# A two-layer convolution kernel: GpSimd takes over one in four of layer 0's lower-half subtractions, and half the statistics loads of image 1 move

## The chip, the cores and the metric

The kernel runs on one core of one Trainium2 chip. The metric is the device time of the whole kernel in microseconds (us); smaller is better. Before the change the median of three runs is 3040.13 us (3039.94 to 3044.93). Engines are named PE (matrix multiply), DVE (VectorE), ACT (ScalarE), POOL (GpSimd) and SP (SyncE, which here only issues DMAs).

## What is computed

Eight images of 8 channels by 1024 by 1024 pixels pass through two layers. Each layer is: group-normalise over 4 groups of 2 channels, convolve 3 by 3 with bias, add the layer's input.

```python
def _gn(v, G=4, eps=1e-5):
    g = v.reshape(B_, G, C_ // G, H_, W_)
    m = mean(g, axis=(2, 3, 4)); s = var(g, axis=(2, 3, 4))
    return (g - m) / sqrt(s + eps)

x = x + conv3x3(_gn(x), L0_weight) + L0_bias
x = x + conv3x3(_gn(x), L1_weight) + L1_bias
```

So layer 0 of an image needs the mean and variance of the whole image first, and layer 1 needs those of layer 0's whole output.

## The kernel before, in words

An image is laid out as 65 **groups** (g = 0 to 64) of 128 partitions by two lanes of 513 values. A group is a set of input rows. A layer of an image is 64 **steps**, or tasks; step t of layer 0 convolves groups t and t+1 and gives 128 by 1024 outputs. Layer 1 walks the image backwards, from step 63 to step 0. The whole program is 1024 tasks, numbered n. Image 0's layer 0 comes first (tasks 0 to 63), then ten tasks of image 1's layer 0; from then on layer 1 of image b-1 and layer 0 of image b alternate (54 pairs), followed by ten tasks of layer 1 alone (the tail of y) and ten of the next image's layer 0 (the head of x). The last 64 tasks are layer 1 of image 7.

The multiplies run in float16 with each value split into an upper and a lower half. The upper half of a group is `factor * group` rounded to float16, made by ACT (L428); the lower half is `factor * group - upper`, made by DVE in one SCALAR_TENSOR_TENSOR (L773, `split_low`). PE multiplies both halves (L534, 48 matmuls a task). Layer 1 also needs one column beside each group, copied by POOL (L842, semaphore `sided`), and takes the group's last column away for a rim computation (L846).

Around one task the engines do the following, each in its own program order, and each issues in order, so that a wait holds up everything behind it on that engine:

- SP issues the loads. Groups of x and y go into `ins`, a ring of 4 buffers (INS). A load waits until the buffer's previous group has its lower half (`low_done`). The **chunks**, 64 per image, are a second read of x for the statistics alone; they go into free places of `y_cache`, a ring of 4, and wait for `chunk_done` of DVE. The function `schedule` sets the task at which each chunk is loaded and read.
- POOL, after task n: issues the store of task n's output (L857, waits for the output), then `take_rim` for task n+2 (L842 and L846, layer 1), then `pad` for task n+4 (L827, waits for the landing of that group, adds a constant to its edge; layer 0 only).
- ACT, after task n: writes the output out of PSUM (L461, `evacuate`), then makes the upper half for task n+3 (`LOOK` = 3, L428). The half buffers are a ring of 6 (SPLITS).
- DVE, after task n: statistics of layer 0's output (L785, two BATCH_NORM_STATS2), statistics of the chunks due (L608, two each), the lower half for task n+3, and in some tasks a piece of the chain that turns sums into factors (L623 to L743).

`SEAM` is 32. Steps of layer 0 below it store their output y in memory through `outs`, a ring of 4; from it on the output stays in `y_cache`, and nothing is stored. Layer 1 then reads its first 32 groups from the cache, and the rest by loads into `ins`. Before the main part, 64 chunks of image 0 are read alone, which takes about the first 90 us.

## Time and profile before

| | us |
|---|---|
| median of three runs | 3040.13 |
| profiled execution, its own time | 3044.61 |
| its span in the trace | 3042.8 |
| PE busy | 2767.5 |
| DVE busy | 2671.8 |
| ACT busy | 2308.7 |
| POOL busy | 866.6 |

The profiled execution is one of its own, and 4.48 us above the median; sums below are made against its 3044.61. No engine is busy all the time, and each stage of the program has its own limit, so the stages are read one by one. A task ends with one ACT write out of PSUM (L461), so the stages below are cut at the ends of these writes. A window row gives the busy time of PE, PE's weight loads, DVE, ACT and POOL in this order, then the granted clock of PE, the share of time that the 16 DMA engines were busy, and their rate. The stages of the first images are 109 to 244 us (tasks 1 to 31, layer 0 of image 0 below the seam), 244 to 357 (tasks 32 to 63), 357 to 395 (head of image 1), then for image 1: 395 to 520 (pairs 0 to 21), 520 to 572 (pairs 22 to 31), 572 to 693 (pairs 32 to 53), 693 to 726 (tail of y), 726 to 753 (head of image 2). Images 2 to 7 repeat these, and image 7 has no chunks to read for a next one.

### The profile page before, as it was taken

Reading aid. Unit: us, or ns where it says so; the run is one execution under the profiler, and the core shown is the slowest. Engines: PE = TensorE matmul, PEld = TensorE weight load, DVE = VectorE, ACT = ScalarE, POOL = GpSimd, SP = SyncE. Lnnn points to the kernel's source line nnn. Section 1 sums busy time; section 2 is a strip of 40 time slices with the busy share of each in tenths; the row PEclk is TensorE's granted clock in tenths of the full one; section 3 lists DMA queues with packets and bytes.
Section 4 is the critical chain, followed back from the end, with each engine's and each line's share of the span. In section 5 each row is a group of like instructions: output and inputs, shape, how many; then the busy total and the mean of one; then the engine's idle time right before and its main releaser. Section 6 shows DMA issues by size and latency. Waiting matters only on the chain.

```text
span 3042.8 us, 112915 instructions
## 1 busy us (share of the span) xinstructions
PE 2767.5 (91%) x50080; PEld 1719.7 (57%) x50080; DVE 2671.8 (88%) x3640; ACT 2308.7 (76%) x2098; POOL 866.6 (28%) x2364
## 2 busy tenths in 40 slices
PE   0577899999999999999999999999999999999998
PEld 0233565656565575545655565555655557779766
DVE  8999999998999889988999989999899988777653
ACT  0356677887787877877888778878788778888787
POOL 0111223224332333223332233322332233332332
PEclk9999999999999999999999999999999999999999
DMA  9899699999999999999999999999999999879768
GB/s 392 336 414 350 208 347 413 366 389 349 399 403 384 365 351 416 381 390 340 381 416 373 398 336 394 412 369 373 356 411 392 384 355 326 307 252 307 273 257 335
DMA packets 301401, 1095.43 MB, mean 360 GB/s; under 512 B 34160, under 2 KB 34416, under 8 KB 300912
## 3 DMA queue, kind: packets, MB, share of 16 engines
q1 hardware_dynamic: 187904, 680.09, 60.8%
q0 software_dynamic: 112000, 407.42, 33.1%
q8 instruction: 393, 6.44, 0.8%
q10 hardware_dynamic: 1008, 0.69, 0.1%
q14 instruction: 96, 0.79, 0.1%
HBM read 680.70 MB, written 407.37 MB: 358 GB/s over the span
## 4 chain that ended last, share of the span: by engine, by line
DMA 34%; PE 33%; DVE 23%; ACT 5%; POOL 2%; issue 2%; SPq 0%; ACTq 0%; DVEq 0%; POOLq 0%
PE conv L534 32%; DMA ins<-x 31%; DVE split L773 10%; DVE x_moments L608 6%; DVE y_moments L785 4%; ACT split L428 4%; POOL ins L827 2%; DMA y<-outs 1%; DMA ins<-y 1%; ACT outs L461 1%; DMA y_cache<-x_rows 1%; DVE mv_y L629 1%; DVE mv_x L623 0%; SPq L354 0%; PE stat L506 0%
## 5 line engine op out<-in xcount | busy, mean ns | idle before, releaser
L534 PE MATMUL conv<-split,w_high 64*64 64x512 f16 x32768 | 2244.5, 380 | 139.3 <-POOL split L842 76.7
L534 PEld LDWEIGHTS conv<-split,w_high 64*64 64x64 f16 x32768 | 1120.5, 107 | 840.9 <-issue 124.3
L534 PE MATMUL conv<-split,w_low 64*64 64x512 f16 x16384 | 1300.4, 378 | 0.0
L428 ACT ACTIVATE split<-ins,factor 128x1026 f16<-128x1026 f32 (+1 forms) x784 | 896.1, 1144 | 474.1 <-POOL ins L827 400.9
L773 DVE SCALAR_TENSOR_TENSOR split<-ins,factor,split 128x1026 f16<-128x1026 f32 (+1 forms) x784 | 1001.1, 1279 | 264.0 <-ACT split L428 250.9
L461 ACT ACTIVATE outs<-conv,shift,undo 128x1024 f32<-128x1024 f32 x760 | 910.7, 1198 | 165.5 <-PE conv L534 142.8
L534 PEld LDWEIGHTS conv<-split,w_low 64*64 64x64 f16 x16384 | 577.7, 107 | 327.3 <-issue 7.0
L608 DVE BATCH_NORM_STATS2 x_moments<-y_cache 128x6 f32<-128x512 f32 x940 | 595.2, 680 | 8.1 <-DMA y_cache<-x_rows 7.8
L827 POOL TENSOR_TENSOR ins<-ins,pads 128x4 f32<-128x4 f32 x520 | 210.0, 404 | 1135.7 <-DMA ins<-x 1058.5
L857 POOL DMA_DIRECT2D out<-outs x512 | 289.3, 565 | 600.6 <-ACT outs L461 583.1
L773 DVE SCALAR_TENSOR_TENSOR split<-y_cache,factor,split 128x1024 f16<-128x1024 f32 x256 | 324.7, 1271 | 41.0 <-ACT split L428 41.0
L461 ACT ACTIVATE y_cache<-conv,shift,undo 128x1024 f32<-128x1024 f32 x256 | 306.2, 1196 | 59.2 <-PE conv L534 59.1
L785 DVE BATCH_NORM_STATS2 y_moments<-outs 128x6 f32<-128x512 f32 x512 | 328.0, 683 | 16.1 <-ACT outs L461 14.6
L785 DVE BATCH_NORM_STATS2 y_moments<-y_cache 128x6 f32<-128x512 f32 x512 | 327.5, 681 | 12.1 <-ACT y_cache L461 11.5
L428 ACT ACTIVATE split<-y_cache,factor 128x1024 f16<-128x1024 f32 x256 | 290.4, 1138 | 7.2 <-DVE undo L705 7.2
L857 POOL DMA_DIRECT2D y<-outs x256 | 140.2, 548 | 359.1 <-ACT outs L461 358.5
L842 POOL COPY split<-pad_split 128x4 f16<-128x4 f16 x520 | 124.5, 239 | 0.2
L846 POOL COPY rim<-split 128x4 f16<-128x4 f16 x520 | 120.4, 232 | 4.7 <-DVE split L773 2.8
L493 PE MATMUL stat<-mv_x,ones_sb 128*128 128x4 f32 x16 | 3.3, 274 | 93.9 <-DVE mv_x L623 93.9
L493 PEld LDWEIGHTS stat<-mv_x,ones_sb 128*128 128x128 f32 x16 | 2.6, 203 | 96.8 <-issue 95.2
L608 DVE BATCH_NORM_STATS2 x_moments<-ins 128x6 f32<-128x512 f32 x84 | 53.7, 681 | 0.0
L506 PE MATMUL stat<-own,band_sb 64*64 64x1 f32 x384 | 20.6, 204 | 28.4 <-DVE own L694 28.4
(70 smaller groups left out, 312.1 us busy)
## 6 DMA issues: line engine op xcount, KB each, us to landing
ins<-x SPq DMA_DIRECT2D x520, 513.0 KB, 7.5
out<-outs POOLq DMA_DIRECT2D x512, 512.0 KB, 7.2
y_cache<-x_rows SPq DMA_DIRECT2D x470, 512.0 KB, 9.4
y<-outs POOLq DMA_DIRECT2D x256, 512.0 KB, 7.9
ins<-y SPq DMA_DIRECT2D x256, 512.0 KB, 6.6
ins<-x_rows SPq DMA_DIRECT2D x42, 512.0 KB, 6.9
y_end<-y_cache POOLq DMA_DIRECT2D x8, 512.0 KB, 6.8
ins<-y_end SPq DMA_DIRECT2D x8, 256.0 KB, 5.4
```

The costliest lines, as they stand in the source:

```text
L428: nc.scalar.activation(half_of(l, b, g, 0), source(l, b, g), ACT.Identity, scale=factor[:, l, b % 2:b % 2 + 1]).then_inc(high_done[l], 1)
L461: nc.scalar.activation(to, conv[:, n % 2, :, :], ACT.Identity, scale=scale, bias=shift[:, l, b % 2, 0:1]).then_inc(evac_done, 1)
L506: last = pe.matmul(stat[lane * HALF:(lane + 1) * HALF, l, 8 + col:9 + col], band_sb[0:HALF, of, n // 2, n % 2, :], own[0:HALF, OWN_AM, l:l ...
L534: last = pe.matmul(conv[lane * HALF:(lane + 1) * HALF, n % 2, h, :], weights[l][ks, b % 2, of, dg, dn, :], split[ks, slot, half, lane, dn: ...
L608: last = nc.vector.bn_stats(x_moments[:, at:at + 6], buffer[:, lane, :])
L629: link(nc.vector.bn_aggr(mv_y[:, :], y_moments[:, :]))
L773: nc.vector.scalar_tensor_tensor(half_of(l, b, g, 1), source(l, b, g), factor[:, l, b % 2:b % 2 + 1], half_of(l, b, g, 0), ALU.mult, ALU.s ...
L785: last = nc.vector.bn_stats(y_moments[:, at:at + 6], src)
L827: padding = nc.gpsimd.tensor_tensor(ends, ends, pads[:, b % 2, 4 * variant:4 * variant + 4].rearrange("p (l e) -> p l e", l=LANES), ALU.add)
L842: nc.gpsimd.tensor_copy(split[:, slot, :, :, 0], pad_split[:, k.image % 2, :, :]).then_inc(sided, 1)
L846: nc.gpsimd.tensor_copy(rim[:, :, :, g, 0], split[:, slot, :, :, PAIRS]).then_inc(rim_taken, 1)
L857: pool.dma_start(to, outs[:, m % OUTS, :, :]).then_inc(stored[m % OUTS], 16)
```

## The change

Four things change.

- A list `shared` names groups of layer 0 whose lower half POOL makes instead of DVE. In image 0 these are the odd groups from 5 to 31 (14) and the groups above 32 that 3 does not divide (21); in images 1 to 7 they are the groups 6, 10, ... 62 (15 each). That is 35 + 105 = 140 of 520.
- For a shared group ACT, behind the upper half, also writes `factor * group` in float32 over the group itself, in its `ins` buffer (semaphore `scaled`). POOL then subtracts the upper half from it (`low_shared`). In POOL's program order this stands behind the padding of task n+4.
- The second chunk of a task moves from tasks 0 to 13 to tasks 32 to 45. There are 64 chunks as before.
- The side column of layer 1 (L842 before) is taken out of `take_rim` and is made for task n+3 instead of n+2, ahead of the padding.

```diff
--- before.py
+++ after.py
@@ -75,7 +75,8 @@
         tasks.append(Task(0, 0, t))
     index = 0
     for t in range(T - 14):
-        for _ in range(2 if t < CHUNKS - T + 14 else 1):
+        for _ in range(2 if seam <= t < seam + CHUNKS - T + 14 else 1):
             put(chunks, t, (1, index))
             index += 1
     assert index == CHUNKS
@@ -199,6 +200,11 @@
         for item in chain_at[n]:
             if item[:2] == ("F", 1):
                 finished.update(dict.fromkeys(item[2], max(finished.values()) + 1))
+    shared = [place(0, b, g) for b in range(B) for g in range(4, T + 1)
+              if (g % 4 == 2 if b else g % 2 if g <= SEAM else g % 3)]
 
 
     def transfers(k):
@@ -281,6 +287,8 @@
         padded = sem("padded")
         high_done = [sem(f"high_done{l}") for l in range(2)]
         low_done = [sem(f"low_done{l}") for l in range(2)]
+        scaled = sem("scaled")
+        low_shared = sem("low_shared")
         sided = sem("sided")
         rim_taken = sem("rim_taken")
         rim_padded = sem("rim_padded")
@@ -323,6 +331,15 @@
             k = Load("chunk", image, index)
             return loaded_into(k), loaded[load_at[k] % INS], 16 * transfers(k)
 
+        def lower_half(layer, image, g):
+            at = place(layer, image, g)
+            if layer:
+                return low_done[1], at + 1
+            if at in shared:
+                return low_shared, shared.index(at) + 1
+            return low_done[0], at + 1 - sum(i <= at for i in shared)
         def source(layer, image, g):
             if cached(layer, g):
                 return y_cache[:, cache_slot(image, g - 1 - SEAM), :, :]
@@ -363,7 +380,7 @@
                         sp.wait_ge(chunk_done, CHUNKS * before.image + before.index + 1)
                     else:
                         l = "xy".index(before.kind)
-                        sp.wait_ge(low_done[l], place(l, before.image, before.index) + 1)
+                        sp.wait_ge(*lower_half(l, before.image, before.index))
                 to, signal = loaded_into(k), loaded[i % INS]
                 if k.kind == "x":
                     sp.dma_start(to, x[k.image, k.index, :, :, :]).then_inc(signal, 16)
@@ -427,6 +444,10 @@
                             act.wait_ge(rim_taken, place(*before) + 1)
                     nc.scalar.activation(half_of(l, b, g, 0), source(l, b, g), ACT.Identity,
                                          scale=factor[:, l, b % 2:b % 2 + 1]).then_inc(high_done[l], 1)
+                    if l == 0 and at in shared:
+                        nc.scalar.activation(source(0, b, g), source(0, b, g), ACT.Identity,
+                                             scale=factor[:, 0, b % 2:b % 2 + 1]).then_inc(scaled, 1)
 
             def evacuate(n, k):
                 l, b, t = k
@@ -526,7 +547,7 @@
                             if l == 1:
                                 pe.wait_ge(sided, place(l, b, g) + 1)
                         if g in new and part == 2:
-                            pe.wait_ge(low_done[l], place(l, b, g) + 1)
+                            pe.wait_ge(*lower_half(l, b, g))
                         for dn in range(2):
                             for h, lane in TILES:
                                 of = int(l == 1 and t == 0 and (h, lane) == (0, 0))
@@ -769,6 +790,8 @@
             def split_low(k):
                 l, b = k.layer, k.image
                 for g in new_groups(k):
+                    if l == 0 and place(0, b, g) in shared:
+                        continue
                     dve.wait_ge(high_done[l], place(l, b, g) + 1)
                     nc.vector.scalar_tensor_tensor(
                         half_of(l, b, g, 1), source(l, b, g), factor[:, l, b % 2:b % 2 + 1], half_of(l, b, g, 0),
@@ -832,14 +855,27 @@
                         padding = nc.gpsimd.tensor_scalar(row, row, pads[:, b % 2, 11 + variant:12 + variant], None, ALU.add)
                     padding.then_inc(padded, 1)
 
-            def take_rim(k):
+            def split_low(k):
+                for g in new_groups(k):
+                    at = place(0, k.image, g)
+                    if at in shared:
+                        pool.wait_ge(scaled, shared.index(at) + 1)
+                        nc.gpsimd.tensor_tensor(half_of(0, k.image, g, 1), source(0, k.image, g),
+                                                half_of(0, k.image, g, 0), ALU.subtract).then_inc(low_shared, 1)
+            def side(k):
 
                 if k.step == T - 1:
                     pool.wait_ge(params_ready[1], k.image + 1)
                 for g in new_groups(k):
+                    slot = half_at[1, k.image, g] % SPLITS
+                    pool.wait_ge(high_done[1], place(1, k.image, g) + 1)
+                    nc.gpsimd.tensor_copy(split[:, slot, :, :, 0], pad_split[:, k.image % 2, :, :]).then_inc(sided, 1)
+            def take_rim(k):
+                for g in new_groups(k):
                     at, slot = place(1, k.image, g), half_at[1, k.image, g] % SPLITS
-                    pool.wait_ge(high_done[1], at + 1)
-                    nc.gpsimd.tensor_copy(split[:, slot, :, :, 0], pad_split[:, k.image % 2, :, :]).then_inc(sided, 1)
                     pool.wait_ge(low_done[1], at + 1)
                     if g == T and k.image > 0:
                         pool.wait_ge(rim_conv, k.image)
@@ -867,8 +903,12 @@
                 store(n, k)
                 if n + 2 < len(tasks) and tasks[n + 2].layer == 1:
                     take_rim(tasks[n + 2])
+                if n + LOOK < len(tasks) and tasks[n + LOOK].layer == 1:
+                    side(tasks[n + LOOK])
                 if n + LOOK + 1 < len(tasks) and tasks[n + LOOK + 1].layer == 0:
                     pad(tasks[n + LOOK + 1])
+                if n + LOOK < len(tasks) and tasks[n + LOOK].layer == 0:
+                    split_low(tasks[n + LOOK])
 
             for s in range(OUTS):
                 pool.wait_ge(stored[s], 16 * len(range(s, len(stores), OUTS)))
```

In DVE's program order, task 13 of image 0 and the next read as follows before. L785 are the statistics of the output, L608 those of a chunk (x4 is two chunks, x2 one), L773 the lower half.

```order
L785 BN_STATS y_moments<-outs 128x6 x2
L608 BN_STATS x_moments<-y_cache 128x6 x4
L773 SCALAR_TENSOR_TENSOR split<-ins,factor,split 128x1026
L785 BN_STATS y_moments<-outs 128x6 x2
L608 BN_STATS x_moments<-y_cache 128x6 x2
L773 SCALAR_TENSOR_TENSOR split<-ins,factor,split 128x1026
```

Two tasks at about the same place after the change (L808, L629 and L796 are the same three lines):

```order
L808 BN_STATS y_moments<-outs 128x6 x2
L629 BN_STATS x_moments<-y_cache 128x6 x2
L808 BN_STATS y_moments<-outs 128x6 x2
L629 BN_STATS x_moments<-y_cache 128x6 x2
L796 SCALAR_TENSOR_TENSOR split<-ins,factor,split 128x1026
```

The second chunk of a task has gone from below the seam, and every second lower half too.

In POOL's program order, in the alternating part of an image below the seam, before:

```order
L857 DMA out<-outs 128x1024
L842 COPY split<-pad_split 128x4
L846 COPY rim<-split 128x4
L857 DMA y<-outs 128x1024
L827 TENSOR_TENSOR ins<-ins,pads 128x2x2
```

And after, at a pair whose layer-0 group is shared (L893 is the store, L882 the rim copy, L863 the subtraction, L873 the side column, L850 the padding):

```order
L893 DMA out<-outs 128x1024
L882 COPY rim<-split 128x4
L863 TENSOR_TENSOR split<-ins,split 128x1026
L893 DMA y<-outs 128x1024
L873 COPY split<-pad_split 128x4
L850 TENSOR_TENSOR ins<-ins,pads 128x2x2
```

The subtraction stands between the two stores, the next store, side column and padding are behind it, and the side column now stands ahead of the padding instead of behind it.

In image 0 below the seam, POOL after the change; before, only the padding and the store alternate:

```order
L850 TENSOR_TENSOR ins<-ins,pads 128x2x2
L863 TENSOR_TENSOR split<-ins,split 128x1026
L893 DMA y<-outs 128x1024
L850 TENSOR_TENSOR ins<-ins,pads 128x2x2
L893 DMA y<-outs 128x1024
```

Here the subtraction for task n+3 stands behind the padding for task n+4.

## Rows read from the trace of the kernel before

**Rows 1.** Windows by stage: stretch, length, busy (count) per engine, PEclk, DMA share, GB/s

```profile
109.00:179.20 70.20, 48.76 (x696) 21.39 (x688) 67.20 (x98) 31.27 (x28) 11.24 (x27) 0.85 1.01 396
179.20:244.10 64.90, 47.43 (x816) 22.31 (x816) 62.29 (x86) 38.13 (x35) 12.99 (x34) 1.00 1.02 415
244.10:290.40 46.30, 37.57 (x660) 18.18 (x664) 45.73 (x66) 31.33 (x29) 6.12 (x16) 1.00 0.91 347
290.40:356.60 66.20, 54.02 (x890) 30.90 (x886) 65.00 (x115) 41.39 (x39) 12.39 (x22) 0.92 0.56 185
356.60:394.70 38.10, 31.57 (x520) 21.42 (x516) 36.92 (x74) 23.79 (x22) 8.66 (x22) 0.91 0.80 278
394.70:520.00 125.30, 118.81 (x2117) 75.84 (x2112) 114.71 (x150) 98.05 (x89) 39.29 (x110) 0.97 1.01 398
520.00:571.90 51.90, 51.90 (x967) 35.62 (x960) 51.10 (x66) 44.84 (x41) 12.06 (x41) 1.00 0.98 352
571.90:693.30 121.40, 116.52 (x2115) 64.51 (x2108) 112.97 (x142) 97.38 (x89) 35.86 (x88) 1.00 1.00 385
725.70:753.10 27.40, 25.90 (x481) 22.41 (x477) 26.60 (x37) 23.89 (x25) 11.41 (x23) 1.00 0.96 375
2550.70:2665.50 114.80, 114.80 (x2128) 82.34 (x2124) 83.54 (x89) 98.71 (x90) 36.41 (x110) 1.00 0.89 310
```

**Rows 2.** Timeline of DVE, image 0, two chunks a task: start, us, instruction, [idle before]

```profile
148.48 1.28 DVE L785 BATCH_NORM_STATS2 y_moments<-outs 128x6 f32<-128x512 f32 x2
149.67 2.45 DVE L608 BATCH_NORM_STATS2 x_moments<-y_cache 128x6 f32<-128x512 f32 x4
152.58 1.29 DVE L773 SCALAR_TENSOR_TENSOR split<-ins,factor,split 128x1026 f16<-128x1026 f32 x1 [0.45 <-ACT split L428]
```

**Rows 3.** Timeline of POOL and ACT, image 0, one chunk a task

```profile
214.80 0.19 POOL L827 TENSOR_TENSOR ins<-ins,pads 128x4 f32<-128x4 f32 x1 [2.98 <-DMA ins<-x]
...
218.55 0.19 POOL L827 TENSOR_TENSOR ins<-ins,pads 128x4 f32<-128x4 f32 x1 [2.98 <-DMA ins<-x]
...
218.78 1.15 ACT L428 ACTIVATE split<-ins,factor 128x1026 f16<-128x1026 f32 x1 [1.52 <-POOL ins L827]
219.84 1.19 ACT L461 ACTIVATE outs<-conv,shift,undo 128x1024 f32<-128x1024 f32 x1
```

**Rows 4.** Timeline of DVE, the same stretch of image 0

```profile
219.97 1.29 DVE L773 SCALAR_TENSOR_TENSOR split<-ins,factor,split 128x1026 f16<-128x1026 f32 x1
221.17 1.28 DVE L785 BATCH_NORM_STATS2 y_moments<-outs 128x6 f32<-128x512 f32 x2
222.37 1.27 DVE L608 BATCH_NORM_STATS2 x_moments<-y_cache 128x6 f32<-128x512 f32 x2
```

**Rows 5.** DMA issues, us to landing: in 179-244, 395-520, 572-693 and 2863-2949 us

```profile
ins<-x SPq DMA_DIRECT2D x17, 513.0 KB, 12.2
...
y<-outs POOLq DMA_DIRECT2D x22, 512.0 KB, 8.1
...
ins<-x SPq DMA_DIRECT2D x20, 513.0 KB, 7.2
...
out<-outs POOLq DMA_DIRECT2D x32, 512.0 KB, 3.2
```

**Rows 6.** Lines of POOL, kept apart by shape: busy us, mean ns, idle before

```profile
L827 POOL TENSOR_TENSOR ins<-ins,pads 128x4 f32<-128x4 f32 x520 | 210.0, 404 | 1135.7 <-DMA ins<-x 1058.5 <-DVE pads L707 75.6
```

**Rows 7.** Timeline, POOL's only wide operation (first) and a padding beside a DVE instruction

```profile
1402.95 1.58 POOL L832 TENSOR_SCALAR ins<-ins,pads 128x511 f32<-128x511 f32 x1
...
258.25 1.27 DVE L773 SCALAR_TENSOR_TENSOR split<-ins,factor,split 128x1026 f16<-128x1026 f32 x1
...
258.36 1.22 POOL L827 TENSOR_TENSOR ins<-ins,pads 128x4 f32<-128x4 f32 x1 [2.35 <-DMA ins<-x]
```

**Rows 8.** Waits: who waited for whom, us in total, times, longest

```profile
PE conv L534 <- POOL split L842: 76.7, 65, 2.1
```

**Rows 9.** Timeline of PE where it waits for image 1's factors

```profile
341.53 1.14 PE L506 MATMUL stat<-own,band_sb 64*64 64x1 f32 x13 [4.22 <-DVE own L694]
```

## Prediction

> **What bounds the kernel now.** I read the table of windows by stage first, then the timelines of DVE, POOL, ACT and SP inside a stage, then the DMA issues, then the waits. In [rows 1] the reader is to see that the limit changes by stage. PE needs 2.6 us a task where nothing else limits it: in 2550.7 to 2665.5 us it is busy all of 114.8 us for 44 tasks, and so in 520 to 571.9. In image 0 it is far from that. Tasks 1 to 31 (109 to 244.1 us) take 135.1 us, or 4.36 us each, tasks 32 to 63 take 112.5 us, or 3.5 each, and DVE is busy for 67.2 of 70.2, 62.3 of 64.9, 45.7 of 46.3 and 65.0 of 66.2 us. DVE bounds nearly all of image 0.
>
> [rows 2] show why the first 14 tasks take 5 us: output statistics, two chunks, one lower half, start to start 1.19 + 2.9 + 1.2 with 0.45 of waiting. [rows 3, 4] show the tasks with one chunk: the padding comes every 3.75 us (214.80, 218.55), DVE starts its three items 1.2 us apart, about 3.6 us of work, so 0.15 us remain, in which all wait for the landing. DMA is busy with share 1.02 at 415 GB/s there [rows 1]; one task moves a load of x, a chunk and a store, 1.57 MB, which over 3.75 us is 419 GB/s, near the row's 415. So from 179 us on DVE and DMA are within 5% of each other.
>
> In images 1 to 6 the stretches 395 to 520 and 571.9 to 693.3 take 2.85 and 2.76 us a task, with DMA at share 1.00 or 1.01 and DVE at 92 to 93% [rows 1]. I read them as bound by DMA, with DVE close behind. In 520 to 571.9 PE is full.
>
> **The change part by part.** Sums are against the profiled execution's own 3044.6 us.
>
> *The chunks below the seam.* Fourteen chunks leave tasks 0 to 13. With half of the lower halves gone too, DVE's work is 2.4 us a task plus 1.2 every second task, 3.0 us; DMA keeps its 1.57 MB a task. So DMA alone sets the pace. 31 tasks at 3.75 us are 116 us; I take 3.8 for a shorter queue (below), 118 us, against 135.1: **-17 us**. If the pace is 3.9 it is -14, at 3.75 it is -19.
>
> *The chunks above the seam.* Tasks 32 to 45 gain 14 chunks of 1.2 us each, 16.8 us of DVE's time, and lose, over tasks 32 to 63, 19 lower halves of 1.19 us, 22.6 us. There is no store there, so a task of x and two chunks moves the same 1.57 MB and needs 3.75 us, below DVE's 1.2 + 2.4 + 0.4 = 4.0. Net -5.8 us of a stretch in which DVE is 98% busy; of this I take **-5**, since behind task 50 PE's 2.6 us comes near and the chain of factors has its own length ([rows 9]: PE waits 4.22 us for DVE there). Subtractions of POOL that hold a lower half of DVE (below) cost some back: ten of DVE's remain there, each held between 0 and 1 us, in the mean 0.2: **+2**.
>
> *The price of the subtraction.* No row shows it. The nearest is POOL's only wide operation, 511 values with one input in 1.58 us [rows 7], so 1026 values in 3.2 us. From below, DVE does the same shape in 1.27; from above, twice the 3.2 if the second input is read in turn, 6.3. I take 3.2. The Trainium skill's "GPSIMD Engine Reference", section "Performance versus the Vector engine", has 4497 ns for a two-input operation on 2048 values; an estimate from that page is 2.25 us for ours, and the sum would be the same, since neither 2.25 nor 3.2 fills a period of 3.75.
>
> *Does POOL have the place?* In image 0 below the seam the subtraction starts behind the padding at 218.55 + 0.2, and the next padding is due 3.75 us later, with a store of 0.57 us. 0.2 + 3.2 + 0.57 = 4.0 in every second task, 0.8 in the other: it fits. Above the seam there is no store, two of three tasks have it, and 3.4 is below 4.0. In later images POOL is busy 31% [rows 1].
>
> *The port.* A padding of 4 values takes about 0.2 us but 404 ns in the mean [rows 3, 6], and [rows 7] show one that started at 258.36 beside DVE's lower half (258.25, 1.27 us) and took 1.22 us: it ended just behind it. So POOL's two-input operations wait for L773. What L773 does behind a long one of POOL no row shows; I take it to wait until that ends. In image 0 below the seam the subtraction runs from about landing + 0.2 to + 3.4, the next upper half is ready at landing + 1.4, and DVE with two statistics of 2.4 us before it reaches that lower half at about + 2.4 to + 3; it is held up to 1 us, and DVE has 1.5 us spare in two tasks. The Trainium skill's "SBUF — State Buffer", section "Who interferes with whom", calls the shared pair an exclusive lock that whoever starts first holds for the whole instruction. By that rule every subtraction can also stop a lower half for up to its full length; with a long subtraction that is a part of rival C. The padding's row agrees for the one order; no row here has the other.
>
> *ACT.* 140 writes more at about 1.15 us (1.15 and 1.19 for its two kinds in [rows 3]). In image 0 ACT idles 1.5 us of 3.75; in a pair of later images it has 98 busy of 125 us, so 1.15 in eight tasks (22 us) is covered. Its next output write is later by up to 1.1 us, hidden while PE has its second PSUM buffer.
>
> *The rings.* A shared group is kept longer in `ins`: with the scaling, the wait behind the next padding and 3.2 instead of 1.2 us about 4 us longer in image 0. One cycle of a buffer there is 15 us (four tasks), of which 12.2 is the load's flight [rows 5]; a free-running transfer needs 3.2 [rows 5], so the rest is queue and gives way. This is where 3.8 instead of 3.75 comes from. In 571.9 to 693.3 x and y share the ring, a cycle is two pairs, 11 us, and the flight is 7.2 [rows 5]: less to give.
>
> *Heads and factors.* Each head of x loses two lower halves of DVE (groups 6 and 10). Head of image 1: **-1**; the six others, which run at 2.74 us a task against 2.6 [rows 1], together **-2** of the 1.4 us each that there is.
>
> *The side column.* PE waited 76.7 us in 65 waits for it [rows 8], since POOL stood before the padding of a landing not yet there. That wait goes; what is late next is the same landing, whose group PE needs one task later, in stretches that DMA sets. I count **-2**, between 0 and the rival below. The 105 subtractions of images 1 to 7 remove 125 us of DVE's work, and for that I count **0**, since DMA or PE sets the pace there.
>
> Sum: -17 - 5 + 2 - 1 - 2 - 2 = -25, so 3019.6 us for an execution like the profiled one. That one was 4.5 above the median of its runs, so the median after is **3015**.
>
> **The rivals.** *A: the late landing was no full bound.* If the side column's wait, and DVE's 92%, kept DMA from its best, both kinds of stretch in images 1 to 6 go toward 2.6 us. There are 44 tasks in each: 10.9 and 7 us above the floor, about 107 us in six images. The GB/s of 385 in the second against 415 in image 0 speak for it, a share of 1.01 against. If a third comes, -36 more: about 2980.
>
> *B: slower.* SP issues in order. Where x and y share the ring (five shared groups in each 572-to-693 stretch) and where stores wait behind the subtraction (five in each 395-to-520 stretch: outputs fly 8.1 us [rows 5] and their ring cycles in 11), a buffer returned late holds up every load, chunk or write behind it. That is 60 groups in six images, each late by 2 (scaling, and 3.2 for 1.2, less what DVE gains) to 4 us. Above 25/60 = 0.42 us that reaches the path for each, the gain is gone; at 1 us each it is +60 - 25: about 3075. For it: the tight rings. Against: POOL itself waits over 1058 us for landings [rows 6], so mostly the queue, not the ring, is late.
>
> *C: no change.* The subtraction costs 6.3 us. Two of three tasks above the seam then need 13.2 us of POOL in three tasks against 12 of DVE, and below it 7.3 of 7.5; each lower half near it is held 3 or 4 us. That takes 10 us in image 0 and, at 0.15 us for each of 105, 15 later: about 3040. That the change does less than it says I exclude by the program orders shown.
>
> **Numbers.** Forecast 0.66 (its own range 3002 to 3032), A 0.10, B 0.12, C 0.12. About 0.2%, 6 us, is what a measurement tells from no change. Faster by more: 0.66 of the forecast less 0.01, A, and 0.02 of C: 0.77. Slower by more: 0.11 of B and 0.02 of C, 0.13. The rest 0.10. The range for eight in ten: 2984 (most of A) to 3044 (C and the first part of B).
>
> **What will show it.** The windows: tasks 1 to 31 in 116 to 121 us at about 410 GB/s with DVE near 80%; tasks 32 to 63 in 107 to 112 with DVE still above 95%. The subtraction's row: 2.2 to 3.4 us, more if held. The row of L773 grows in its mean if POOL holds it, and the padding's above 404 ns. The waits of PE for the side column near zero. The DMA-bound stretches at 2.85 and 2.76 us a task within 1%; longer waits of SP for POOL's subtraction, and ACT's for landed stores, would be B. What would make me wrong: a subtraction of 6 us, or a stretch of images 1 to 6 that moves by more than 2 us either way.

## The result and the profile after

The changed kernel takes 3088.18 us (median of four runs, 3086.07 to 3090.39) against 3040.03 us of the kernel before on the same chip: a ratio of 1.016, 95% interval 1.0139 to 1.0181. It is 48 us slower, where 25 us less were forecast. The execution profiled is one of 3088.83 us. A measurement of this kernel tells about 0.2% from no change, so this is a loss of eight times that.

The page of the changed kernel, its head and part 1 (busy us, share of the span, instructions):

```profile
span 3087.0 us, 113055 instructions
PE 2782.8 (90%) x50080; PEld 1658.0 (54%) x50080; DVE 2510.3 (81%) x3500; ACT 2442.7 (79%) x2238; POOL 1170.9 (38%) x2504
```

The work did move as the change says: DVE has 161 us less, ACT 134 and POOL 304 more. No engine became full. Windows by stage as in [rows 1], of the changed kernel, cut at the ends of ACT's last write of each stage (columns as there: length, busy of PE, PEld, DVE, ACT, POOL, PE's clock, DMA share, GB/s). The first four are tasks 1 to 13, 14 to 31, 32 to 45 and 46 to 63 of image 0; then the head of image 1, its pairs 0 to 21, 22 to 31 and 32 to 53, the head of image 2, and pairs 0 to 21 of image 7:

```profile
109.00:155.60 46.60, 37.05 (x640) 18.61 (x636) 38.12 (x58) 34.66 (x32) 21.16 (x31) 0.96 1.02 412
155.60:225.80 70.20, 52.64 (x876) 25.71 (x868) 55.87 (x83) 49.19 (x46) 29.25 (x45) 0.95 1.03 415
225.80:292.10 66.30, 44.51 (x652) 19.78 (x656) 53.68 (x85) 40.76 (x37) 23.49 (x25) 0.90 0.95 337
292.10:357.20 65.10, 53.37 (x900) 30.38 (x896) 54.41 (x102) 51.38 (x50) 31.54 (x33) 0.92 0.60 196
357.20:396.30 39.10, 30.42 (x515) 18.78 (x507) 37.93 (x73) 25.46 (x24) 12.70 (x24) 0.91 0.77 273
396.30:520.40 124.10, 117.89 (x2133) 67.36 (x2126) 108.51 (x144) 103.17 (x94) 54.80 (x115) 0.99 1.01 395
520.40:571.40 51.00, 51.00 (x952) 28.64 (x944) 46.63 (x63) 47.05 (x44) 18.22 (x44) 1.00 1.00 374
571.40:699.60 128.20, 118.29 (x2112) 62.28 (x2107) 107.42 (x138) 102.55 (x94) 41.98 (x94) 0.99 0.98 363
734.20:763.80 29.60, 28.88 (x528) 24.50 (x520) 24.33 (x34) 26.22 (x28) 16.76 (x25) 1.00 0.95 355
2597.90:2711.00 113.10, 113.06 (x2092) 65.06 (x2096) 76.01 (x84) 102.38 (x94) 50.48 (x115) 1.00 0.88 308
```

The table adds up such stages over the program, for both kernels and for two experiments told below (image 0 alone shared; side column alone). Stage sums are of one profiled execution of each kernel. Pairs 22 to 31, which PE fills, take 307 to 311 us in all kernels but one of those below. Stages that PE doesn't fill differ more without a cause: the head of image 1 takes 35.4 us in one kernel and 38.1 in another with the same work there, so single differences of 2 or 3 us say nothing.

| stage, us | before | after | image 0 alone | side column alone |
|---|---|---|---|---|
| image 0, tasks 1 to 13 | 65.5 | 47.0 | 46.9 | 65.5 |
| image 0, tasks 14 to 31 | 69.8 | 70.1 | 70.4 | 69.5 |
| image 0, tasks 32 to 45 | 46.3 | 66.3 | 66.0 | 46.0 |
| image 0, tasks 46 to 63 | 66.2 | 65.1 | 62.4 | 65.5 |
| images 1 to 6, pairs 0 to 21 | 740.4 | 744.4 | 736.9 | 735.1 |
| images 1 to 6, pairs 22 to 31 | 309.5 | 309.1 | 309.0 | 308.0 |
| images 1 to 6, pairs 32 to 53 | 741.1 | 768.4 | 738.7 | 741.2 |
| heads of x of images 2 to 7 | 166.2 | 179.6 | 171.6 | 170.7 |
| image 7, pairs 0 to 21 | 114.8 | 113.1 | 113.1 | 113.1 |
| image 7, pairs 32 to 53 | 114.3 | 114.7 | 114.4 | 114.4 |

So there are three facts to explain. Below the seam image 0 gained 18.2 us, as forecast. Above it, it lost 18.9 instead of gaining 3. And images 1 to 6 lost 44 us by the table, 27 in pairs 32 to 53 and 13 in the heads, where the sum had a gain of 5.

**The loss above the seam.** SP, POOL, ACT and DVE of the changed kernel in tasks with two chunks, timelines (start, us, engine and instruction, idle before it and who ended it); SP's first and second pair of lines stand three tasks apart:

```profile
251.89 1.51 SPq L371 DMA_DIRECT2D y_cache<-x_rows  x2
253.45 0.43 SPq L386 DMA_DIRECT2D ins<-x  x1
...
267.06 1.51 SPq L371 DMA_DIRECT2D y_cache<-x_rows  x2
268.62 0.43 SPq L386 DMA_DIRECT2D ins<-x  x1
...
260.55 0.20 POOL L850 TENSOR_TENSOR ins<-ins,pads 128x4 f32<-128x4 f32 x1 [2.01 <-DMA ins<-x]
260.70 2.00 POOL L863 TENSOR_TENSOR split<-ins,split 128x1026 f16<-128x1026 f32 x1
...
260.78 1.15 ACT L445 ACTIVATE split<-ins,factor 128x1026 f16<-128x1026 f32 x1 [1.01 <-POOL ins L850]
261.84 1.19 ACT L482 ACTIVATE y_cache<-conv,shift,undo 128x1024 f32<-128x1024 f32 x1
...
261.01 2.46 DVE L629 BATCH_NORM_STATS2 x_moments<-y_cache 128x6 f32<-128x512 f32 x4
263.38 1.27 DVE L796 SCALAR_TENSOR_TENSOR split<-ins,factor,split 128x1026 f16<-128x1026 f32 x1
264.57 1.28 DVE L808 BATCH_NORM_STATS2 y_moments<-y_cache 128x6 f32<-128x512 f32 x2
265.76 2.46 DVE L629 BATCH_NORM_STATS2 x_moments<-y_cache 128x6 f32<-128x512 f32 x4
```

The reader is to see a circle. In SP's order the two chunks of a task stand ahead of its load of x, and each chunk waits until DVE has read the one four places before it. The load issued at 253.45 is the one whose landing lets the padding start at 260.55, 7.1 us later. The upper half follows at 260.78, the write of an output at 261.84, its statistics at 264.57, the chunks at 265.76, the first of them read at 267.0. Only then do the next chunks go out (267.06) and behind them the load at 268.62. That is 15.17 us for three tasks, 5.06 a task. Neither DVE (81% busy in 225.8 to 292.1) nor DMA (337 GB/s against 412 below the seam) is the limit; each waits for the other.

**The loss in images 1 to 6.** PE, ACT, POOL and DVE of the changed kernel in a pair between 32 and 53, timelines, cut to what belongs together:

```profile
634.67 0.91 POOL L850 TENSOR_TENSOR ins<-ins,pads 128x4 f32<-128x4 f32 x1 [1.51 <-DMA ins<-x]
...
635.61 1.15 ACT L445 ACTIVATE split<-ins,factor 128x1026 f16<-128x1026 f32 x1 [1.62 <-POOL ins L850]
636.67 1.14 ACT L449 ACTIVATE ins<-ins,factor 128x1026 f32<-128x1026 f32 x1
637.71 1.19 ACT L482 ACTIVATE y_cache<-conv,shift,undo 128x1024 f32<-128x1024 f32 x1
...
638.95 0.63 PE L555 MATMUL conv<-split,w_high 64*64 64x512 f16 x8 [1.78 <-ACT y_cache L482]
...
638.93 1.28 DVE L808 BATCH_NORM_STATS2 y_moments<-y_cache 128x6 f32<-128x512 f32 x2 [2.21 <-ACT y_cache L482]
```

The landing is late, and the padding, of 0.2 us when alone, takes 0.91 beside a lower half of DVE; so ACT stands 1.62 us in front of it. When it comes, the upper half, the scaling and then the output write run back to back. PE waits 1.78 us for that write, DVE 2.21. Without the scaling the write would start 1.04 us sooner. ACT is idle one fifth of the stretch, but here that idle time lies in front of the scaling, not behind it. In pairs 32 to 53 of images 1 to 6 together, about 120 of ACT's 152 us of idle time stand in front of upper halves that wait for a padding or a landing, and 29 in front of output writes.

The wait costs a second time, on PE itself. PE of the changed kernel after one such wait, timeline:

```profile
591.67 0.63 PE L555 MATMUL conv<-split,w_high 64*64 64x512 f16 x8 [2.26 <-ACT y_cache L482]
592.12 0.62 PE L555 MATMUL conv<-split,w_low 64*64 64x512 f16 x8
592.55 1.89 PE L555 MATMUL conv<-split,w_high 64*64 64x512 f16 x16
```

Sixteen matmuls that take 1.04 us elsewhere in this stretch take 1.89: from 592.6 to 596.0 the granted clock is 0.50, the lower of the two levels (1.2 and not 2.4 GHz), behind two waits of PE for ACT's writes, of 0.87 and 2.26 us. In pairs 32 to 53 of images 1 to 6 the clock is 1.00 in all six stretches of the kernel before, and 0.97 to 1.00 in the changed one; PE is busy for 710 us there instead of 701. So 9 of the 27 us are slower matmuls and not waiting. The forecast had no such term.

From the table of waits of the changed kernel (who waits for whom: us in all, times, longest), to be read against [rows 8]:

```profile
POOL split L873 <- ACT split L445: 454.2, 299, 4.9
POOL split L863 <- ACT ins L449: 150.4, 110, 5.7
PE conv L555 <- ACT outs L482: 79.6, 78, 4.1
PE conv L555 <- ACT y_cache L482: 73.0, 54, 4.1
```

POOL waits 150.4 us for ACT's scaling. PE's 76.7 us for the side column are gone, and in their place stand its waits for ACT's output writes: 152.6 us, where the kernel before has these two:

```profile
PE conv L534 <- ACT outs L461: 45.0, 40, 3.4
PE conv L534 <- ACT y_cache L461: 4.0, 4, 1.3
```

Part of this is a mere change of name, since the side column alone, without any sharing, also brings them to 85.7 + 41.0 us at no change of the time (below). And the groups with the new instructions (busy us, mean ns of one, idle before):

```profile
L449 ACT ACTIVATE ins<-ins,factor 128x1026 f32<-128x1026 f32 x140 | 159.1, 1137 | 0.0
L863 POOL TENSOR_TENSOR split<-ins,split 128x1026 f16<-128x1026 f32 x140 | 288.0, 2057 | 150.5 <-ACT ins L449 150.4
```

### The profile page after: what moved, and what is told of

It reads as the page before. It is cut to its first block, busy times and chain, and to the rows that moved or that the text cites. A ratio compares the mean times of both kernels' runs of the same rounds, so it can differ in the third digit from the quotient of the medians.

```text
span 3087.0 us, 113055 instructions
## 1 busy us (share of the span) xinstructions
PE 2782.8 (90%) x50080; PEld 1658.0 (54%) x50080; DVE 2510.3 (81%) x3500; ACT 2442.7 (79%) x2238; POOL 1170.9 (38%) x2504
## 4 chain that ended last, share of the span: by engine, by line
PE 40%; DMA 27%; DVE 16%; ACT 8%; issue 5%; POOL 3%; SPq 0%; ACTq 0%; DVEq 0%
PE conv L555 39%; DMA ins<-x 17%; DMA y<-outs 6%; DVE split L796 5%; DVE x_moments L629 4%; DVE y_moments L808 3%; DMA ins<-y 3%; ACT y_cache L482 2%; ACT split L445 2%; ACT outs L482 2%; ACT ins L449 2%; POOL split L863 2%; POOL ins L850 1%; DMA y_cache<-x_rows 1%; DVE mv_y L650 1%
## 5 line engine op out<-in xcount | busy, mean ns | idle before, releaser
L555 PEld LDWEIGHTS conv<-split,w_high 64*64 64x64 f16 x32768 | 1082.7, 107 | 913.3 <-ACT outs L482 129.1
L796 DVE SCALAR_TENSOR_TENSOR split<-ins,factor,split 128x1026 f16<-128x1026 f32 (+1 forms) x644 | 822.5, 1280 | 178.6 <-ACT split L445 172.8
L555 PEld LDWEIGHTS conv<-split,w_low 64*64 64x64 f16 x16384 | 557.3, 107 | 355.9 <-issue 14.8
L629 DVE BATCH_NORM_STATS2 x_moments<-y_cache 128x6 f32<-128x512 f32 x940 | 594.5, 678 | 7.9 <-DMA y_cache<-x_rows 7.7
L808 DVE BATCH_NORM_STATS2 y_moments<-y_cache 128x6 f32<-128x512 f32 x512 | 327.5, 681 | 169.4 <-ACT y_cache L482 168.6
L808 DVE BATCH_NORM_STATS2 y_moments<-outs 128x6 f32<-128x512 f32 x512 | 328.3, 683 | 152.5 <-ACT outs L482 151.5
L893 POOL DMA_DIRECT2D out<-outs x512 | 289.1, 565 | 423.5 <-ACT outs L482 405.0
L796 DVE SCALAR_TENSOR_TENSOR split<-y_cache,factor,split 128x1024 f16<-128x1024 f32 x256 | 325.1, 1273 | 38.2 <-ACT split L445 38.1
L850 POOL TENSOR_TENSOR ins<-ins,pads 128x4 f32<-128x4 f32 x520 | 167.7, 323 | 473.2 <-DMA ins<-x 402.2
L863 POOL TENSOR_TENSOR split<-ins,split 128x1026 f16<-128x1026 f32 x140 | 288.0, 2057 | 150.5 <-ACT ins L449 150.4
L873 POOL COPY split<-pad_split 128x4 f16<-128x4 f16 x520 | 148.9, 287 | 471.9 <-ACT split L445 454.2
L893 POOL DMA_DIRECT2D y<-outs x256 | 142.1, 555 | 274.5 <-ACT outs L482 264.9
L449 ACT ACTIVATE ins<-ins,factor 128x1026 f32<-128x1026 f32 x140 | 159.1, 1137 | 0.0
L882 POOL COPY rim<-split 128x4 f16<-128x4 f16 x520 | 126.1, 244 | 48.9 <-DVE split L796 48.1
L629 DVE BATCH_NORM_STATS2 x_moments<-ins 128x6 f32<-128x512 f32 x84 | 53.6, 680 | 0.2 <-DMA ins<-x_rows 0.2
```

The source lines that it names most:

```text
L449: nc.scalar.activation(source(0, b, g), source(0, b, g), ACT.Identity, scale=factor[:, 0, b % 2:b % 2 + 1]).then_inc(scaled, 1)
L555: last = pe.matmul(conv[lane * HALF:(lane + 1) * HALF, n % 2, h, :], weights[l][ks, b % 2, of, dg, dn, :], split[ks, slot, half, lane, dn: ...
L629: last = nc.vector.bn_stats(x_moments[:, at:at + 6], buffer[:, lane, :])
L796: nc.vector.scalar_tensor_tensor(half_of(l, b, g, 1), source(l, b, g), factor[:, l, b % 2:b % 2 + 1], half_of(l, b, g, 0), ALU.mult, ALU.s ...
L808: last = nc.vector.bn_stats(y_moments[:, at:at + 6], src)
L850: padding = nc.gpsimd.tensor_tensor(ends, ends, pads[:, b % 2, 4 * variant:4 * variant + 4].rearrange("p (l e) -> p l e", l=LANES), ALU.add)
```

## The experiments

Medians stand against the kernel before on the same chip, with the ratio's 95% interval. The kernel before has medians of 3038.99 to 3040.52 us on the four chips used, so a difference between kernels of different groups carries 1 or 2 us of that. The theory after the traces had two parts: the chunks' circle makes the loss above the seam, and one of ACT's writes, POOL's subtraction or the later buffer makes that of images 1 to 6.

### First group: take the change apart

**Old chunk places, the rest of the change kept.**

```diff
-        for _ in range(2 if seam <= t < seam + CHUNKS - T + 14 else 1):
+        for _ in range(2 if t < CHUNKS - T + 14 else 1):
```

> The changed kernel with the chunks where they were (second chunk in tasks 0 to 13). Theory 1, a loop: SP issues the two chunks of a task ahead of the next load of x, each chunk waits for DVE to have read the one four before it, so with two chunks a task the loads of x follow DVE by only two tasks, and a task takes about 5 us whatever DVE's sum is. Then tasks 1 to 13 are at 5.0 us again although DVE has less to do there (65 us against 47 in the changed kernel), tasks 32 to 45 fall from 66 to 45-52 us, and the whole is within 5 us of the changed kernel (3083 to 3093). Rival 1, POOL's subtraction is what slows tasks 32 to 45 (two groups of three there): they stay at 58 us or more with one chunk a task, and the whole is slower than the changed kernel by 10 us or more.

Measured: 3085.12 us, ratio 1.0148 (1.0115 to 1.018). Tasks 1 to 13 take 68.1 us, tasks 32 to 45 take 42.3. The window of tasks 1 to 13 in this kernel:

```profile
109.00:176.70 67.70, 44.13 (x640) 19.95 (x636) 57.25 (x85) 35.00 (x32) 21.74 (x31) 0.87 0.97 374
```

Half of DVE's lower halves are gone there and DVE is busy for only 57 of 67.7 us, and yet the tasks are as slow as before: DVE's work, which [rows 2] show, was not the only limit of 5 us a task. This doesn't by itself show the circle below the seam, since DMA is near its own limit there: a load of x, two chunks and a store are 2.1 MB, which at the row's 415 GB/s of [rows 1] is an estimated 5.05 us, and DMA's share is 0.97. Above the seam tasks 32 to 45 are shorter than the 45 to 52 expected, with two of three groups shared, so POOL's subtraction isn't what slowed them. The loss is nearly the whole one, so most of it isn't in the chunks.

**The moved chunks alone** (the same line changed in the kernel before, nothing shared).

> The kernel before with only the move of the second chunks to tasks 32 to 45. Theory 1: tasks 1 to 13 fall from 65 to 48 us, tasks 32 to 45 rise from 46 to 66-70, so the move by itself gives nothing (3036 to 3046). Rival 1: DVE, now with 1.2 + 2.4 + 1.2 us a task there, gives 67 us too; this run tells what the move is worth, not which of the two holds.

Measured: 3039.02 us, ratio 0.9992 (0.998 to 1.0004). Tasks 32 to 45 take 65.7 us, with all lower halves on DVE. The move gains below the seam what it loses above: no change by itself, and the 20 us in tasks 32 to 45 need no POOL. Which limit makes them this run can't tell: DVE, with 4.8 us of work a task, is busy for 64.8 of the 65.7 us.

**The side column alone** (`side` and its place in POOL's order, in the kernel before).

```diff
-            def take_rim(k):
+            def side(k):
...
+                if n + LOOK < len(tasks) and tasks[n + LOOK].layer == 1:
+                    side(tasks[n + LOOK])
```

> The kernel before with only the side column made one task earlier, ahead of the padding. Theory 2: harmless, PE's 77 us of waits for it go and the time falls by 0 to 10 us. Rival 2: the column now waits for ACT's upper half of task n+3 and so holds POOL, whose padding and stores come late (454 us of such waits in the changed kernel): slower by 10 to 20 us, in the stretches of images 1 to 6.

Measured: 3038.78 us, ratio 1.0 (0.9985 to 1.0014). Pairs 0 to 21 are 5 us shorter in six images, the heads of x 4.5 longer. PE's wait of 76.7 us is gone and PE's waits for ACT are 126.7 us instead of 49.0: a wait of PE was removed and came back under another name, at no change of the time. That the same late landing stands behind both is argued from the timelines. The 5 us of pairs 0 to 21 are no more than executions differ by; the heads are longer in each of the six images (28.0 to 28.7 us against 27.4 to 27.9).

**Sharing in image 0 only.**

```diff
-    shared = [place(0, b, g) for b in range(B) for g in range(4, T + 1)
+    shared = [place(0, b, g) for b in range(1) for g in range(4, T + 1)
```

> The changed kernel with POOL's subtraction in image 0 alone; images 1 to 7 have DVE's again, with the side column as changed. Theory 3, the shared groups of images 1 to 6 cost by ACT's extra write on the path (about 1 us for each in heads and in the stretches where x and y are both loaded): heads go from 30.0 back to 27.5-28 us, pairs 32 to 53 from 128 to 121-125, the whole falls by 35 to 45 us, to 3043-3053. Rival 2 (the side column is what costs there): the whole falls by under 15 us.

Measured: 3037.92 us, ratio 0.9996 (0.9981 to 1.0011). That is lower than expected (3043 to 3053). The whole 50 us between this and the changed kernel are the 105 shared groups of images 1 to 7: 0.48 us each, and 0.55 for each of the 92 that don't lie in image 7's pairs, which lose nothing. The mean hides the places. By the table, pairs 32 to 53 lose 29.7 us for 30 shared groups, 1 us each, so nearly the whole scaling; the heads 8.0 for 12; pairs 0 to 21 7.5 for 30; and pairs 22 to 31, which PE fills, nothing for 18.

### Second group: which engine's part costs it

**ACT scales, DVE subtracts** (POOL's part undone).

```diff
                     if l == 0 and place(0, b, g) in shared:
+                        dve.wait_ge(scaled, shared.index(place(0, b, g)) + 1)
+                        nc.vector.tensor_tensor(half_of(0, b, g, 1), source(0, b, g), half_of(0, b, g, 0),
+                                                ALU.subtract).then_inc(low_shared, 1)
                         continue
...
-                if n + LOOK < len(tasks) and tasks[n + LOOK].layer == 0:
-                    split_low(tasks[n + LOOK])
```

> The changed kernel, but DVE does the subtraction of the 140 shared groups (from the scaled group); ACT still scales them in place, POOL does none. Theory 3a, ACT's write of 1.04 us stands in front of the next write out of PSUM, which PE waits for: the stretches of images 1 to 6 stay as slow as in the changed kernel (pairs 32 to 53 at 127-129 us, heads of x at 29.5-30), the whole at 3080-3095, perhaps a little above for DVE's lost relief. Theory 3b, POOL's subtraction (its 2 us in front of stores and padding, the late buffer) is what costs: pairs 32 to 53 at 122-125, heads at 28.5, the whole at 3040-3050.

Measured: 3073.96 us, ratio 1.0115 (1.01 to 1.013), a little below the 3080 to 3095 of theory 3a. Pairs 32 to 53 take 759.6 us and the heads 179.7. From its waits:

```profile
PE conv L555 <- ACT y_cache L482: 78.0, 55, 3.7
PE conv L555 <- ACT outs L482: 70.8, 65, 4.2
```

PE waits as in the changed kernel (148.8 us against 152.6), though GpSimd subtracts nothing: 36 of the 50 us are there. Here it is DVE that waits for the scaled group, 151.9 us; in the changed kernel POOL does.

**POOL subtracts, ACT scales nothing**.

```diff
-                    if l == 0 and at in shared:
-                        nc.scalar.activation(source(0, b, g), source(0, b, g), ACT.Identity,
-                                             scale=factor[:, 0, b % 2:b % 2 + 1]).then_inc(scaled, 1)
...
-                        pool.wait_ge(scaled, shared.index(at) + 1)
+                        pool.wait_ge(high_done[0], at + 1)
```

> The changed kernel without ACT's scaling: POOL subtracts from the group as it lies there, so the lower halves of shared groups leave the factor out. Theory 3a: the cost in images 1 to 6 goes, pairs 32 to 53 at 121-124 us, heads at 28.5, the whole at 3035-3048. Theory 3b: it stays, 3075 or more. In tasks 32 to 45 both keep 64 to 67 us, since the loop of the chunks holds there.

Measured: 3046.67 us, ratio 1.0021 (1.0011 to 1.003). By the same rows of the table, images 1 to 6 lose 6 us against the kernel before and 8 against the side column alone, where the changed kernel loses 44 and 47. SP's own waits of this kernel and, as the second line, of the changed one:

```profile
SPq L386 <- POOL split L859: 285.3, 88, 5.6
```

```profile
SPq L386 <- POOL split L863: 329.8, 86, 6.6
```

SP waits nearly as long for POOL here as in the changed kernel, at a sixth of the loss. The buffer that comes back late behind GpSimd is therefore not what costs most of the time.

**The scaling behind the next output write, the subtraction a task later.**

```diff
...
+                if n + 2 < len(tasks) and tasks[n + 2].layer == 0:
+                    scale_group(tasks[n + 2])
...
+                if n + 2 < len(tasks) and tasks[n + 2].layer == 0:
+                    split_low(tasks[n + 2])
...
```

> The changed kernel with ACT's scaling of a shared group behind the next write out of PSUM instead of ahead of it, and POOL's subtraction one task later, right behind the store. Theory 3a (order on ACT): the write that PE waits for is early again, 3040-3060. Rival 3c (the buffer of the shared group, now given back 2 to 3 us later still, is what costs): as slow as the changed kernel or slower, 3085-3120. If ACT's total work is the limit and not its place, 3075-3090.

Measured: 3141.13 us, ratio 1.034 (1.0325 to 1.0355), above all that was expected. Pairs 22 to 31 now take 325.1 us and pairs 32 to 53 take 790.8. A wait that the changed kernel has for 8.0 us has grown:

```profile
PE conv L559 <- POOL split L867: 82.0, 79, 3.1
```

The scaling no longer stands in front of that output write, but the lower half itself is late for PE, and PE still waits 123.5 us for ACT's writes. So this didn't test ACT's part by itself; it shows that the lead of three tasks has no room for one more. ACT's part needed the next kernels.

### Third group: ACT's time and the wait, apart

These three have no sharing. They take the kernel with the side column alone (3038.78 us) and let ACT make writes that nobody reads, at the place of the scaling and for the same 140 groups.

**Two such writes, 0.61 us together.**

```diff
+                    if l == 0 and g >= 4 and (g % 4 == 2 if b else g % 2 if g <= SEAM else g % 3):
+                        for v in range(2):
+                            if dummies[0] >= 2:
+                                act.wait_ge(dummy, dummies[0] - 1)
+                            dummies[0] += 1
+                            nc.scalar.activation(scratch[:, 256 * v:256 * v + 256], band_sb[:, v, :, :, :].rearrange("p a b n -> p (a b n)"),
+                                                 ACT.Identity).then_inc(dummy, 1)
...
```

> The kernel before with the side column one task earlier and, behind the upper half of each of the 140 groups that the change shares, two small ACT writes of 256 values (together about 0.85 us) that nobody reads; DVE makes all lower halves. No buffer is kept longer and POOL has nothing more to do. Theory 3a (ACT's time ahead of the write out of PSUM is the cost): +20 to +33 us against the side column alone (3060-3072), pairs 32 to 53 and heads of x longer as with the real scaling. Rival 3d (the group's buffer given back later is the cost): 3038-3045.

Measured: 3050.73 us, ratio 1.0029 (1.0017 to 1.0041), 12 us over the side column alone. That is less than theory 3a's 3060 to 3072 and more than rival 3d's 3038 to 3045.

**Three such writes** (`for _ in range(3)`).

> As e13, with three such ACT writes (about 1.0 us in all) behind the upper halves of the 140 groups; nobody waits for them. If ACT's time ahead of the write out of PSUM is all of the scaling's price (3a), pairs 32 to 53 of images 1 to 6 take 757-762 us in sum as in e5 (741 with the side column alone) and the whole is 3065-3080. If the late lower half is the larger part (3e), 743-749 us and 3048-3060.

Measured: 3064.17 us, ratio 1.0067 (1.0044 to 1.0091), 25 us over the side column alone; by the interval it could be 13 to 28 us over the kernel before. Pairs 32 to 53 take 754.8 us, between the two forecasts. ACT's timeline in pairs 32 to 53:

```profile
611.28 1.15 ACT L433 ACTIVATE split<-ins,factor 128x1026 f16<-128x1026 f32 x1 [1.19 <-POOL ins L840]
612.34 1.01 ACT L441 ACTIVATE scratch<-band_sb 128x256 f16<-128x256 f32 x3
613.26 1.19 ACT L474 ACTIVATE y_cache<-conv,shift,undo 128x1024 f32<-128x1024 f32 x1
```

The three take 0.92 us from the first start to the output write; by the 92 groups outside image 7's pairs that is 85 us of ACT's time, of which 25 reach the end (the profiled executions put 4 us of it in image 0, 14 in pairs 32 to 53). Work that nobody waits for and that touches no shared buffer costs 0.28 us a group. It stands between a late upper half and an output write, and the clock of PE falls with it: 0.98 in the mean of pairs 32 to 53, where the side column alone has 1.00.

**The same, and DVE's lower half waits for them.**

```diff
+                    if l == 0 and place(0, b, g) in marked:
+                        dve.wait_ge(dummy, 3 * marked.index(place(0, b, g)) + 3)
...
```

> As e15, and DVE's lower half of these groups also waits for the last of the three writes, as the subtraction of a scaled group has to. By 3a the same time as e15, within 5 us. By 3e 10 to 25 us more than e15, near e5 (3074) with its 760 us for pairs 32 to 53.

Measured: 3079.62 us, ratio 1.012 (1.0096 to 1.0145). Pairs 32 to 53 take 768.4 us, as long as in the changed kernel (768.4), and the heads 179.3 (179.6). From its waits:

```profile
DVE split L788 <- ACT scratch L441: 145.8, 107, 4.0
```

So 15 us more come when the lower half has to wait for ACT's extra writes. Two things follow from that wait, and this kernel doesn't part them: DVE's statistics come later, and so do the lower half and the return of its buffer. In the changed kernel DVE has no such wait, and it is POOL that waits (150.4 us for `L449`). The equal 768.4 us are therefore no proof of the same path.

### Fourth group: the circle opened

**Image 1's chunks issued behind the x load, sharing in image 0 only.** SP issues the chunks of a task after the next task's load; the chunks' count and their readers stay.

```diff
-    shared = [place(0, b, g) for b in range(B) for g in range(4, T + 1)
+    shared = [place(0, b, g) for b in range(1) for g in range(4, T + 1)
...
+                for c in chunks_at.get(n, ()):
+                    if c[0] == 1:
+                        load_chunk(*c)
...
+                    if c[0] == 1:
+                        continue
```

> The kernel with shared groups in image 0 alone, and SP issues the chunks of image 1 one task later, so that a load of x no longer stands behind the two chunks of the task before it. Theory 1 (loop through the chunk ring): tasks 32 to 45 fall from 66 to 56-60 us (DVE's sum is 4.0 us a task), the whole from 3038 to 3026-3032. Rival 1b (DVE's and DMA's work, no loop): unchanged, 3036-3040; if the chunks then land late, DVE waits for them and it is slower.

Measured: 3025.69 us, ratio 0.9952 (0.9935 to 0.9968): faster than both kernels. The window of tasks 32 to 45, and SP's timeline in it:

```profile
225.90:281.10 55.20, 42.26 (x652) 19.08 (x656) 53.09 (x84) 40.66 (x38) 25.80 (x25) 0.91 1.01 397
```

```profile
250.28 1.51 SPq L371 DMA_DIRECT2D y_cache<-x_rows  x2
251.84 0.60 SPq L386 DMA_DIRECT2D ins<-x  x1
253.84 1.51 SPq L371 DMA_DIRECT2D y_cache<-x_rows  x2
255.40 0.44 SPq L386 DMA_DIRECT2D ins<-x  x1
```

The two loads shown stand 3.56 us apart, the next ones follow at 3.55 and 4.76, and the 14 tasks take 3.94 us each instead of 4.7. DVE is busy for 96% and DMA at 397 GB/s. This is the 4.0 us a task that the prediction had worked out for DVE. It was right as a floor; the circle kept the kernel off it.

**The same order without any sharing** (the same lines of SP and the moved chunks, in the kernel before).

> The kernel before (no group shared, side column as it was) with the second chunks in tasks 32 to 45 and the loads of x ahead of them, as in e9. DVE's sum is then 1.2 + 2.4 + 1.2 = 4.8 us a task there. If DVE's relief by POOL is worth something once the loop is gone, tasks 32 to 45 take 65-68 us here against 55 in e9, and the whole is 3035-3040. If not, it equals e9 (3026).

Measured: 3042.8 us, ratio 1.0003 (0.999 to 1.0017). Tasks 32 to 45 take 62.2 us and tasks 32 to 63 take 130.6, against 55.2 and 118.6 with sharing (65 to 68 and a whole of 3035 to 3040 were expected). DVE is busy for 61.3 of 62.3 us. So the order alone gives nothing, since DVE is then the limit; with GpSimd's help in image 0 it gives the 14 us. The relief by POOL is real there: 12 us of the 17 between the two kernels lie in tasks 32 to 63. They differ by the side column too, which by itself changed nothing.

**The same order for the chunks of all images** (sharing in image 0 only).

> e9 with the chunks of all images, not of image 1 alone, issued one task later, behind the loads of their task. Theory: in images 1 to 6 the loads of x and y no longer stand behind a chunk that waits for DVE, so pairs 32 to 53 fall by 1 to 3 us each, 3010-3022. Rival: a chunk flies 13 us in pairs 0 to 21 and now lands behind its time, DVE waits for it: slower than e9 by 5 us or more.

Measured: 3050.8 us, ratio 1.0031 (1.0016 to 1.0046), so 25 us worse than with image 1's chunks alone, and not the 3010 to 3022 of the theory. DVE, which waits 7.8 us for chunks in the kernel before, waits here as follows, and pairs 32 to 53 take 761.0 us:

```profile
DVE x_moments L634 <- DMA y_cache<-x_rows: 123.0, 129, 5.8
```

There the 64 chunks come due over 50 pairs, one or two a pair, and a chunk issued a task later was late for its reader: this is the rival.

## Why the prediction was wrong, step by step

- **Chunks below the seam, -17.** Right: tasks 1 to 31 went from 135.3 to 117.1 us, -18.2, at 412 and 415 GB/s and with DVE at about 80%.
- **Chunks above the seam, -5.** This step failed. It read the pace of a stretch as the largest of each engine's own work, "below DVE's 1.2 + 2.4 + 0.4 = 4.0". The pace was 4.74 us (66.3 us for 14 tasks). In the run with the moved chunks alone DVE's own work fills the same time, so it doesn't show the circle; the one that only issues image 1's chunks behind the load does: 66.0 us fall to 55.2, 3.94 a task, the 4.0 of the sum. The term came out at +18.9 with the +2 for held lower halves in it. The circle is not the whole miss. With it open tasks 32 to 63 still take 118.6 us, where 107 to 112 were forecast. The sum counted the removed work of DVE nearly in full, but in tasks 46 to 63 DVE has 10.6 us less to do (65.0 to 54.4) for 1.1 us of time, and is busy 84% where "still above 95%" was forecast. PE's wait for image 1's factors is longer there instead, 7.39 us against the 4.22 of [rows 9]; what holds tasks 54 to 63 at 37.2 us (39.0 before) no run takes apart.
- **Held lower halves, +2.** Not the cause of anything large. In [rows 7] a padding waited for DVE; the changed kernel shows the other order too (last section), but only 4 of the 140 subtractions ran into a lower half of DVE.
- **The price of the subtraction, 3.2.** Measured 2.06 us (1.99 to 2.15), so the value taken was 55% too dear, within its bounds of 1.27 and 6.3. The estimate of 2.25 us from the Trainium skill, "GPSIMD Engine Reference", section "Performance versus the Vector engine", is the nearer one. The time doesn't hang on it.
- **POOL's place.** Right: it is 38% busy, PE waits 8.0 us for its subtraction, and POOL's part alone costs 8 us in all (3046.67 against 3038.78).
- **ACT, covered, 0.** This is the step that failed by most. It compared ACT's sum of work with the period ("98 busy of 125") and took the later output write as "hidden while PE has its second PSUM buffer". The scaling without POOL's subtraction costs 36 us over image 0 alone, the subtraction without the scaling 8 over the side column alone. The dummy writes show 0.28 us of each shared group reaching the end by ACT's time alone, 25 us, and 0.44 when DVE's lower half waits for them, 41 us. The changed kernel loses 49 us against the side column alone. ACT's idle time was little cover, since four fifths of it lay in front of upper halves. And a wait of PE also lowered its clock, which the sum didn't have. In image 7 the idle time was cover: with no chunks to read, DMA's share is 0.88, PE is full (113.06 of 113.10 us), and the 13 scalings in its pairs cost nothing (113.1 and 114.7 us against 113.1 and 114.4). Pairs 22 to 31 of the other images agree: PE is full, and 18 scalings cost 1 us at most (309.1 against 308.0).
- **The rings, 3.8 instead of 3.75 a task.** Tasks 14 to 31 take 3.89 us each (70.1 for 18), so a little more than taken; hidden in the first item.
- **The heads, -1 and -2.** Wrong in sign: the six later heads went from 166.2 to 179.6 us. Image 1's went from 38.1 to 39.1, which is within its spread. Of their 13.4 us, 4.5 come with the side column alone; dummies with the wait reach 179.3. They have the same order on ACT, and it costs there too.
- **The side column, -2.** The wait went as forecast, for 0 us.
- **Rival B.** Its 3075 us was the nearest number, by luck and not by its mechanism. It put the price on SP behind a buffer returned late. The run without scaling keeps that (285 us of waiting) and loses 8 us. Rivals A and C are out: no stretch came nearer to 2.6 us a task, and the subtraction costs 2.06 us, not 6.3.

What stays open is how the loss in images 1 to 6 divides behind its cause, the scaling. ACT's time alone accounts for about 25 of the 49 us, by dummies that take 0.92 us and not the scaling's 1.04 to 1.14; POOL's part alone for about 8. The other 16 or so appear only where a lower half also waits for the scaling or its stand-in. The kernels that have this wait with no subtraction on POOL (36 and 41 us) put it on DVE, whereas in the changed kernel it is on POOL, and no run parts the late lower half from the late buffer there. How much of each is PE's lower clock is known only for the profiled executions (9 us in pairs 32 to 53). That the scaling would cost nothing if landings were early is argued from image 7 and pairs 22 to 31; no experiment made them early in another stretch.

## What to carry to other kernels

An engine that waits for something late and has work in order behind it has no slack at that place, however idle it is over the stretch: look at what stands directly behind the extra instruction, and at which side of it the idle time lies. Before two kinds of transfer share one in-order queue, add up the whole way round (issue, flight, every engine's step, the release that the next issue waits for) and divide by the depth of the ring; where this is more than the busiest engine's work, it sets the pace, and swapping two issues can be worth more than moving work. Take a bundle apart: here the helping engine was worth 12 us in one stage, and its preparation by a third engine cost 36 in the others.

## What the runs showed of the hardware

DVE's lower half and GpSimd's two-input operations kept each other waiting in both orders: the padding behind the lower half in [rows 7], and here the lower half behind the subtraction. POOL and DVE of the changed kernel in the head of image 1, timelines:

```profile
367.11 0.19 POOL L850 TENSOR_TENSOR ins<-ins,pads 128x4 f32<-128x4 f32 x1 [1.45 <-DMA ins<-x]
367.26 1.99 POOL L863 TENSOR_TENSOR split<-ins,split 128x1026 f16<-128x1026 f32 x1
...
367.61 2.73 DVE L796 SCALAR_TENSOR_TENSOR split<-ins,factor,split 128x1026 f16<-128x1026 f32 x1
```

The lower half, 1.27 us when alone, started 0.35 us into the subtraction and took 2.73: it ended 1.09 us after the subtraction did, a little less than it needs by itself. The other three lower halves that overlap a subtraction started in its last 0.31 us and ended 1.09 to 1.24 us after it. A lower half therefore waits for nearly the whole remainder of GpSimd's instruction. The Trainium skill's "SBUF — State Buffer", section "Who interferes with whom", states such a lock, and this row agrees. DVE's statistics don't wait for it: in the timeline of the circle four of them start at 261.01, all but the last beside the subtraction of 260.70 to 262.70, and take 2.46 us, as the four at 265.76. Only these four of the 140 subtractions met a lower half, so on this side the lock cost little.

GpSimd's two-input operation on 1026 values (float32 less float16, to float16) took 2.06 us, 2.0 ns a value, while its one-input one of 511 values took 1.58 us [rows 7], 3.1 ns a value. Here the price of the one kind could not be scaled from the other.
